# Order of work in the edge loop of a message-passing kernel: the edge matmuls ahead of the row expansion, and the one-hot mask at the end of VectorE's turn

## The chip, the cores and the metric

One core of one Trainium2 chip runs the whole program. The metric is device time in microseconds (us), the median of several runs.

## The reference

Four graph networks follow each other on 12,500 nodes of 64 features and 212,500 edges sorted by destination (gathers and sums over edges, with layer norms between them). The change lies in the third one, which has five layers. Each computes

```
h = leaky(x @ W1[l] + b1[l]) @ W2[l] + b2[l]
e = leaky(edge_attr @ We1[l] + be1[l]) @ We2[l] + be2[l]
msg = h[src] * e * dot_scale[l]
agg = segment_sum(msg, dst)
out = x + agg * res_w[l]
x = (out - mean(out)) * rsqrt(var(out) + eps) * ln_g[l] + ln_b[l]
```

The edge loop computes `e`, multiplies it by `h[src]`, and sums over `dst`.

## The kernel before

The loop in question is `hybrid_pass`; it runs once in each of the five layers. Its unit is a *work*: 7 or 8 tiles of 128 edges. A *near* work has its sources and destinations inside one cell of the node grid: 7 tiles whose source rows are taken from SBUF by matmuls with 0/1 masks, which are loaded from HBM. A *far* work has 8 tiles, whose source rows are gathered from HBM by GpSimd, eight indirect DMAs to a work, up to four works ahead. The order is near, far, near, far, and so on, with two near works in succession where a strip of cells ends: 147 near and 124 far works, 271 a pass, 1355 in all.

Each engine has one in-order queue and a function `turn`, written out by hand, that takes one piece from works of different age. With n the number of a work:

- **TensorE, turn n** (lines 1229 to 1237): `hidden_layer(n+3)` (line 1180, the first edge matmul, fp32); if n+2 is near `expand(n+2)` (line 1205, 14 matmuls in two parts of 8 and 6, which pick the source rows into a ring of two pairs of PSUM banks); `edge_features(n+2)` (lines 1188 and 1192, the second edge matmul into bank 5); `add_up(n)` (line 1217 for near and 1225 for far, the sum over destinations).
- **VectorE, the turn whose oldest work is n** (lines 1354 to 1372): `take_sums(n)` (line 1330 for far works); `multiply(n+2)` (line 1285 near, 1288 far; for two works of each strip also lines 1295 to 1307); then for a near n+3 `cell_sums(n+3, 0)` (line 1268), for a far one `one_hot(n+3)` (line 1275, the mask that `add_up(n+3)` takes); `rest_of_high(n+2)` (1313); `leaky(n+4)` (1260); for a near n+3 `cell_sums(n+3, 1)` (1268 again); `low_part(n+2)` (1318); `add_sums_of(n)` (1341, 1350).
- **ScalarE**: `high_part(n+2)` (1150), `copy_hidden(n+4)` (1145), `middle_part(n+2)` (1154).
- **SyncE** loads attributes, masks and indices, each behind a wait on TensorE's `s_hid` or `s_added`, or on landed rows.

The product is split into three bf16 parts: ScalarE copies the high part, VectorE takes the rest, ScalarE copies the middle part, VectorE takes the low part.

The waits that tie the pieces around the change together:

- `edge_features(n+3)` waits until `multiply(n+2)` has read bank 5 (`s_mult`) and until `leaky(n+3)` is done.
- `expand(n+3)` waits for its masks and for free ring banks (`s_free`, given by `cell_sums` and by `take_sums` of far works).
- `cell_sums(n+3, part)` waits for the part of `expand(n+3)` (`s_fill`).
- `multiply(n+3)` waits for `edge_features(n+3)` and, if near, for both `cell_sums(n+3)`.
- `rest_of_high` waits for ScalarE's high part, `low_part` for its middle part.
- `add_up(n)` waits for `low_part(n)` and, if far, for `one_hot(n)` and a free ring bank; `take_sums(n)` waits for `add_up(n)`.

Of the kernel before, what the change touches and what calls it, by code (L numbers as in the profile page):

```python
# [99 lines left out]
def build(nc, L, src_idx, dst_tiles, dst_groups, x_in, attr, l0_params, l1_params, l2_params,  # L100
# [9 lines left out]
    with ctx:  # L110
# [943 lines left out]
        def pair_of_banks(n):  # L1054
            return banks[:, n % 2 * 2:n % 2 * 2 + 2, :].rearrange("p b e -> p (b e)")

        def hybrid_pass(block):
# [115 lines left out]
            @block.tensor  # L1173
            def _(pe):
                def hidden_layer(w):
                    pe.wait_ge(s_attr[w.attr], w.loads * 16)
                    if not w.begins:
                        pe.wait_ge(s_act_hid, w.n)
                    for pair in range(2):
                        ins = pe.matmul(bank[4][:, pair * 2 * P:(pair + 1) * 2 * P], w1[:, pair * P:(pair + 1) * P],  # L1180
                                        attr_buf[:, w.attr, :, :].rearrange("p a e -> p (a e)"), start=True, stop=True)
                    ins.then_inc(s_hid, 1)

                def edge_features(w):
                    pe.wait_ge(s_leaky, w.n + 1)
                    if not w.begins:
                        pe.wait_ge(s_mult, w.n)
                    pe.matmul(bank[5], ones_bf, bias_parts.unsqueeze(1).broadcast_to([P, G, D]), start=True, stop=False)  # L1188
                    for half in range(2):
                        for pair in range(2):  # L1190
                            t, at = 4 * half + 2 * pair, (2 * pair + half) * P
                            ins = pe.matmul(bank[5][:, t * D:(t + 2) * D], hidden[:, w.side, at:at + P], w2,  # L1192
                                            start=False, stop=(half == 1 and pair == 1))
                    ins.then_inc(s_edge, 1)

                def expand(w):
                    pe.wait_ge(s_chunk[w.k], w.s * 16 + 16)
                    pe.sem_inc(s_turn, 1)
                    for part, cells in enumerate((range(0, 4), range(4, CELLS))):
                        pe.wait_ge(s_free, w.op + (part + 1))  # L1200
                        pe.sem_inc(s_turn, 1)
                        to = pair_of_banks(w.ring + part)
                        for j in cells:
                            for side in range(2):
                                ins = pe.matmul(to[:, j % 4 * 2 * P:j % 4 * 2 * P + 3 * D], hot_buf[:, w.k, j, side * P:(side + 1) * P],  # L1205
                                                table_parts[:, 2 * (w.k * CELLS + j) + side, :], start=(side == 0), stop=(side == 1))
                        ins.then_inc(s_fill, 1)

                def add_up(w):
                    pe.wait_ge(s_message, w.n + 3)  # L1210
                    if w.near:
                        if w.k == 0:
                            pe.wait_ge(s_strip, w.s + 1)
                        pe.sem_inc(s_turn, 1)
                        for j in range(CELLS):
                            for half in range(2):
                                ins = pe.matmul(bank[6][:, half * 3 * D:(half + 1) * 3 * D],  # L1217
                                                hot_buf[:, w.k, j, (2 + half) * P:(3 + half) * P], sent[:, w.side, j, :],
                                                start=(w.k == 0 and j == 0 and half == 0), stop=(w.k == CHUNKS - 1 and j == CELLS - 1),
                                                skip_group_check=True)  # L1220
                    else:
                        pe.wait_ge(s_hot, w.g + 1)
                        pe.wait_ge(s_free, w.op + 1)
                        for t in range(G):
                            ins = pe.matmul(pair_of_banks(w.ring)[:, 0:3 * D], group_hot[:, w.slot, t, :], sent[:, w.side, t, :],
                                            start=(t == 0), stop=(t == G - 1))
                    ins.then_inc(s_added, 1)

                def turn(w, w_later, w_ahead):
                    if w_ahead:  # L1230
                        hidden_layer(w_ahead)
                    if w_later and w_later.near:
                        expand(w_later)
                    if w_later:
                        edge_features(w_later)
                    if w:
                        add_up(w)

                pe.sem_inc(s_added, AHEAD)
                turn(None, None, work(0, 0))  # L1240
                turn(None, work(0, 0), work(0, 1))
                turn(None, work(0, 1), work(0, 2))
                with pe.Fori(0, HS // 2) as i:
                    for pos in range(TURN):
                        turn(work(i, pos), work(i, pos + 2), work(i, pos + 3))
                for pos in range(TAIL):
                    turn(work(HS // 2, pos, True), work(HS // 2, pos + 2, True), work(HS // 2, pos + 3, True))

            @block.vector
            def _(dve):  # L1250
# [22 lines left out]
                def one_hot(w):  # L1273
                    dve.wait_ge(s_added, w.n + (AHEAD - 3))
                    dve.tensor_tensor(
                        group_hot[:, w.slot, :, :], bank[7][:, 0:P].unsqueeze(1).broadcast_to([P, G, P]),
                        group_key[:, bass.ds(w.g * G, G)].unsqueeze(2).broadcast_to([P, G, P]), ALU.is_equal).then_inc(s_hot, 1)
# [31 lines left out]
                def rest_of_high(w):  # L1309
                    dve.wait_ge(s_high, w.n + 1)  # L1310
                    if not w.near:
                        dve.sem_inc(s_msg, 1)
                    dve.tensor_tensor(products[:, w.side, 0:w.tiles, :], products[:, w.side, 0:w.tiles, :],
                                      sent[:, w.side, 0:w.tiles, 0:D], ALU.subtract).then_inc(s_left, 1)

                def low_part(w):
                    dve.wait_ge(s_middle, w.n + 1)
                    dve.tensor_tensor(sent[:, w.side, 0:w.tiles, 2 * D:3 * D], products[:, w.side, 0:w.tiles, :],
                                      sent[:, w.side, 0:w.tiles, D:2 * D], ALU.subtract).then_inc(s_message, 1)

                def take_sums(w):
                    if w.near and w.k == CHUNKS - 1:
                        dve.wait_ge(s_added, w.n + (1 + AHEAD))
                        dve.wait_ge(s_acc, w.adds)
                        dve.tensor_reduce(out=strip_total, in_=bank[6][:, 0:6 * D].rearrange("p (h n d) -> p h d n", h=2, n=3),
                                          op=ALU.add, axis=AX.X).then_inc(s_strip, 1)
                    elif not w.near:
                        dve.wait_ge(s_added, w.n + (1 + AHEAD))
                        dve.wait_ge(s_acc, w.adds)
                        dve.tensor_reduce(out=far_total, in_=pair_of_banks(w.ring)[:, 0:3 * D].rearrange("p (n d) -> p d n", n=3),  # L1330
                                          op=ALU.add, axis=AX.X).then_inc(s_free, 1)
# [22 lines left out]
                def turn(w_past, w_next, w_later, w_ahead):  # L1354
                    if w_past:
                        take_sums(w_past)
                    if w_next:
                        multiply(w_next)
                    if w_later and w_later.near:
                        cell_sums(w_later, 0)  # L1360
                    elif w_later:
                        one_hot(w_later)
                    if w_next:
                        rest_of_high(w_next)
                    if w_ahead:
                        leaky(w_ahead)
                    if w_later and w_later.near:
                        cell_sums(w_later, 1)
                    if w_next:
                        low_part(w_next)  # L1370
                    if w_past:
                        add_sums_of(w_past)

# [1450 lines left out]
```

## Time and profile before

| | |
|---|---|
| median of 3 runs | 22674.76 us (22650.86 to 22728.34) |
| profiled execution, its own time | 22674.76 us |
| its span | 22672.7 us |
| TensorE matmuls busy | 12966.2 us (57%) |
| VectorE busy | 11406.3 us (50%) |
| GpSimd busy | 10006.5 us (44%) |
| ScalarE busy | 5335.2 us (24%) |
| granted TensorE clock over the span | 0.735 |

Busy times count an engine's own instructions, not its waits. Ends of TensorE's matmuls are modelled in the profile, their starts are recorded. A timeline row gives start, busy time, engine, line, operation, tiles and count, and in brackets how long the engine had been idle and what ended that. The tile called `early` in the rows is the buffer of the cell sums and far sums, `onehot` that of the products and of the mask, `hidden` that of the hidden edge layer. A releaser "remote" is a semaphore event whose source the profile doesn't name; "issue" is time in which the engine waited for nothing that the profile shows.

### The profile page before, as it was taken

Reading aid. Unit: us, or ns where it says so; the run is one execution under the profiler, and the core shown is the slowest. Engines: PE = TensorE matmul, PEld = TensorE weight load, DVE = VectorE, ACT = ScalarE, POOL = GpSimd, SP = SyncE. Lnnn points to the kernel's source line nnn. Section 1 sums busy time; section 2 is a strip of 40 time slices with the busy share of each in tenths; the row PEclk is TensorE's granted clock in tenths of the full one; section 3 lists DMA queues with packets and bytes.
Section 4 is the critical chain, followed back from the end, with each engine's and each line's share of the span. In section 5 each row is a group of like instructions: output and inputs, shape, how many; then the busy total and the mean of one; then the engine's idle time right before and its main releaser. Section 6 shows DMA issues by size and latency. Waiting matters only on the chain. (4 is left out here: it accounts for less than half of the span.)

```text
span 22672.7 us, 329567 instructions
## 1 busy us (share of the span) xinstructions
PE 12966.2 (57%) x95507; PEld 10907.3 (48%) x95507; DVE 11406.3 (50%) x19693; ACT 5335.2 (24%) x10114; POOL 10006.5 (44%) x10482
## 2 busy tenths in 40 slices
PE   0344444556455666666566666666666666666465
PEld 0222223555345555555455555555555555555454
DVE  7544544444991121212555655565566556555413
ACT  0000000111443333333222222222222222222233
POOL 0455554665014434343455454445444544455342
PEclk9656665555557777778888887878887878778777
DMA  2111111111344434343222222222222222222343
GB/s 75 35 39 39 39 39 40 51 52 49 148 176 116 117 108 115 108 115 103 71 70 69 63 70 67 70 62 70 70 66 68 70 69 64 69 70 70 82 116 90
DMA packets 1284160, 1745.76 MB, mean 77 GB/s; under 512 B 576614, under 2 KB 828390, under 8 KB 1283174
## 3 DMA queue, kind: packets, MB, share of 16 engines
q1 hardware_dynamic: 960833, 1351.53, 19.9%
q0 software_dynamic: 317440, 348.12, 7.9%
q10 hardware_dynamic: 5040, 35.13, 0.4%
q8 instruction: 493, 8.08, 0.1%
q14 instruction: 354, 2.90, 0.0%
HBM read 1425.04 MB, written 308.76 MB: 76 GB/s over the span
## 5 line engine op out<-in xcount | busy, mean ns | idle before, releaser
L1133 POOL DMA_INDIRECT rows_buf<-feature_table,idx_buf x4960 | 4909.1, 990 | 4909.7 <-DMA idx_buf<-src_idx 3013.8
L857 POOL DMA_INDIRECT rows_buf<-feature_parts,idx_buf x2176 | 2054.4, 944 | 2878.2 <-PE banks L912 1897.8
L899 PE MATMUL banks<-sums_space,tmp 128*128 128x192 bf16 x13720 | 2090.6, 277 | 1602.1 <-issue 1109.7
L869 ACT ACTIVATE sums_space<-banks 128x384 bf16<-128x384 f32 x3920 | 1638.1, 452 | 3290.6 <-PE banks L886 2316.3
L886 PE MATMUL banks<-table_parts,tmp 128*128 128x192 bf16 x13720 | 2088.1, 276 | 299.5 <-DMA tmp<-one_hots 280.9
L899 PEld LDWEIGHTS banks<-sums_space,tmp 128*128 128x128 fp8e4 x13720 | 1333.0, 109 | 1869.2 <-issue 1831.8
L1180 PE MATMUL banks<-attr_buf,params 128*128 128x256 f32 x5420 | 1776.9, 454 | 782.9 <-ACT hidden L1145 354.6
L707 POOL DMA_INDIRECT rows_buf<-attention_table,idx_buf x1664 | 1571.9, 945 | 1455.7 <-DVE parts L1447 906.0
L1268 DVE TENSOR_REDUCE early<-banks 128x256 f32<-128x768 f32 (+1 forms) x1470 | 1253.6, 853 | 1861.9 <-remote 1482.3
L1150 ACT ACTIVATE sums_space<-onehot 128x448 bf16<-128x448 f32 (+1 forms) x1355 | 814.2, 601 | 5156.9 <-DVE onehot L1288 1442.6
L1192 PEld LDWEIGHTS banks<-params,hidden 128*128 128x128 f32 x10840 | 1768.0, 231 | 106.3 <-issue 39.0
L1192 PE MATMUL banks<-params,hidden 128*128 128x128 f32 x10840 | 1773.4, 316 | 30.0 <-issue 29.4
L1520 PE MATMUL banks<-far_ident,onehot 128*128 128x512 bf16 x1664 | 924.8, 556 | 1435.4 <-DVE red L1456 908.7
L1456 DVE TENSOR_REDUCE red<-banks 128x8 f32<-128x1024 f32 x832 | 1001.3, 1222 | 1460.8 <-remote 1194.9
L1188 PE MATMUL banks<-rest,parts 128*128 128x512 bf16 x1355 | 603.8, 446 | 1753.7 <-DVEq L1304 656.7
L1180 PEld LDWEIGHTS banks<-attr_buf,params 128*128 128x128 f32 x5420 | 1105.6, 226 | 1008.5 <-ACT hidden L1145 386.5
L886 PEld LDWEIGHTS banks<-table_parts,tmp 128*128 128x128 fp8e4 x13720 | 1412.4, 111 | 338.3 <-issue 298.4
L1205 PE MATMUL banks<-table_parts,tmp 128*128 128x192 bf16 x10290 | 1201.3, 271 | 609.1 <-issue 466.6
L1580 POOL DMA_INDIRECT edge_records<-hidden,idx_buf x1120 | 1120.6, 1001 | 717.1 <-ACT hidden L1623 378.9
L1205 PEld LDWEIGHTS banks<-table_parts,tmp 128*128 128x128 fp8e4 x10290 | 1002.3, 109 | 846.1 <-issue 733.9
L947 DVE TENSOR_REDUCE sums_space<-banks 128x64 f32<-128x192 f32 x272 | 97.2, 357 | 2575.3 <-PE banks L912 2368.8
L1217 PE MATMUL banks<-sums_space,tmp 128*128 128x192 bf16 x10290 | 1147.8, 262 | 327.0 <-issue 310.8
(380 smaller groups left out, 22377.4 us busy)
## 6 DMA issues: line engine op xcount, KB each, us to landing
tmp<-one_hots SPq DMA_DIRECT2D x1715, 448.0 KB
one_hots<-tmp SPq DMA_DIRECT2D x245, 448.0 KB
attr_buf<-attr SPq DMA_DIRECT2D x760, 128.0 KB
attr_buf<-cell_attr SPq DMA_DIRECT2D x735, 128.0 KB
rows_buf<-feature_table,idx_buf POOLq DMA_INDIRECT x4960
gathered_rows<-rows_buf SPq DMA_DIRECT2D x208, 272.0 KB
rows_buf<-gathered_rows SPq DMA_DIRECT2D x208, 272.0 KB
rows_buf<-feature_parts,idx_buf POOLq DMA_INDIRECT x2176
```

The costliest lines, as they stand in the source:

```text
L707: pool.indirect_dma_start(out=slot_rows(u, t), out_offset=None, in_=source, in_offset=bass.IndirectOffsetOnAxis(ap=idx_buf[:, u, t:t + 1], ...
L857: pool.indirect_dma_start(out=far_rows[:, u, t, :], out_offset=None, in_=table3, in_offset=bass.IndirectOffsetOnAxis(ap=idx_buf[:, u, t:t ...
L869: act.activation(cell_rows[:, q, 0:width], bank[q][:, 0:width], ACT.Copy).then_inc(s_cells_sb, 1)
L886: ins = pe.matmul(bank[q][:, j % 2 * 3 * D:(j % 2 + 1) * 3 * D], hot_buf[:, k, j, side * P:(side + 1) * P], table_parts[:, 2 * (k * CELLS ...
L899: ins = pe.matmul(bank[4 + h][:, half * 3 * D:(half + 1) * 3 * D], hot_buf[:, k, j, (2 + half) * P:(3 + half) * P], cell_rows[:, q, j % 2 ...
L1133: pool.indirect_dma_start(out=edge_rows[:, u, t, :], out_offset=None, in_=table, in_offset=bass.IndirectOffsetOnAxis(ap=idx_buf[:, u, t:t ...
L1180: ins = pe.matmul(bank[4][:, pair * 2 * P:(pair + 1) * 2 * P], w1[:, pair * P:(pair + 1) * P], attr_buf[:, w.attr, :, :].rearrange("p a e ...
L1192: ins = pe.matmul(bank[5][:, t * D:(t + 2) * D], hidden[:, w.side, at:at + P], w2, start=False, stop=(half == 1 and pair == 1))
L1205: ins = pe.matmul(to[:, j % 4 * 2 * P:j % 4 * 2 * P + 3 * D], hot_buf[:, w.k, j, side * P:(side + 1) * P], table_parts[:, 2 * (w.k * CELLS ...
L1217: ins = pe.matmul(bank[6][:, half * 3 * D:(half + 1) * 3 * D], hot_buf[:, w.k, j, (2 + half) * P:(3 + half) * P], sent[:, w.side, j, :], s ...
L1268: dve.tensor_reduce(out=cell_row[:, 4 * part:4 * part + cells, :], in_=pair_of_banks(w.ring + part).rearrange("p (j n) -> p j n", j=4)[:, ...
L1580: pool.indirect_dma_start(out=records, out_offset=bass.IndirectOffsetOnAxis(ap=idx_buf[:, slot, t:t + 1], axis=0), in_=record_buf[slot][:, ...
```

## The change

On TensorE, `edge_features` of the work is done before `expand` of the same work, where it was done after it. On VectorE, `one_hot` moves from the place behind `multiply` to one behind `low_part`, ahead of `add_sums_of`. No instruction is added or removed, and every wait keeps its semaphore and value.

```
                 def turn(w, w_later, w_ahead):
                     if w_ahead:
                         hidden_layer(w_ahead)
-                    if w_later and w_later.near:
-                        expand(w_later)
                     if w_later:
                         edge_features(w_later)
+                        if w_later.near:
+                            expand(w_later)
                     if w:
                         add_up(w)
...
                         multiply(w_next)
                     if w_later and w_later.near:
                         cell_sums(w_later, 0)
-                    elif w_later:
-                        one_hot(w_later)
                     if w_next:
                         rest_of_high(w_next)
                     if w_ahead:
...
                         cell_sums(w_later, 1)
                     if w_next:
                         low_part(w_next)
+                    if w_later and not w_later.near:
+                        one_hot(w_later)
                     if w_past:
                         add_sums_of(w_past)
```

## Rows read from the trace of the kernel before

**Rows 1.** The page: busy time by engine, and the clock in 40 slices.
```profile
PE 12966.2 (57%) x95507; PEld 10907.3 (48%) x95507; DVE 11406.3 (50%) x19693; ACT 5335.2 (24%) x10114; POOL 10006.5 (44%) x10482
...
PEclk9656665555557777778888887878887878778777
```

**Rows 2.** Busy time by stretch, second of the five passes, and their sum.
```profile
12921.00:14904.00 1983.00, 1248.06 (x8592) 1061.07 (x8590) 1161.02 (x2075) 484.93 (x810) 980.19 (x989) 0.80 0.26 68
...
sum 9812.00, PE 6253.93 PEld 5287.83 DVE 5807.59 ACT 2420.43 POOL 4892.34; mean PE 1250.79 PEld 1057.57 DVE 1161.52 ACT 484.09 POOL 978.47
```

**Rows 3.** The moved mask and the cell sums, all their instructions.
```profile
L1275 DVE TENSOR_TENSOR onehot<-banks,rows_buf x620: 1202/1212/1226, 10841.4 to 21151.5; 128x1024 bf16<-128x1024 f32 x155
L1268 DVE TENSOR_REDUCE early<-banks x1470: 742/849/959, 10836.7 to 21165.4; 128x256 f32<-128x768 f32 x184
```

**Rows 4.** Groups by line in one pass, VectorE: count, busy, mean, idle before.
```profile
L1268 DVE TENSOR_REDUCE early<-banks 128x256 f32<-128x768 f32 (+1 forms) x293 | 250.0, 853 | 371.9 <-remote 288.3 <-PE banks L1205 76.4 <-issue 6.5
...
L1313 DVE TENSOR_TENSOR onehot<-onehot,sums_space 128x448 f32<-128x448 f32 (+1 forms) x269 | 174.3, 648 | 75.5 <-ACT sums_space L1150 40.4 <-issue 34.3
...
L1285 DVE TENSOR_TENSOR onehot<-banks,early 128x448 f32<-128x448 f32 x146 | 90.0, 617 | 71.3 <-remote 40.9 <-issue 29.8 <-DVEq L1377 0.6
...
L1330 DVE TENSOR_REDUCE early<-banks 128x64 f32<-128x192 f32 x124 | 43.9, 354 | 195.8 <-remote 155.3 <-PE banks L1225 27.0 <-issue 13.5
```

**Rows 5.** VectorE's waits in that pass: total, times, longest.
```profile
DVE early L1330 <- remote: 155.3, 34, 15.5
...
DVE early L1330 <- PE banks L1225: 27.0, 39, 1.2
```

**Rows 6.** Timeline of the shortest pair of works in that pass.
```profile
14878.67 0.62 DVE L1285 TENSOR_TENSOR onehot<-banks,early 128x448 f32<-128x448 f32 x1
14879.21 1.22 DVE L1275 TENSOR_TENSOR onehot<-banks,rows_buf 128x1024 bf16<-128x1024 f32 x1
14879.32 0.58 ACT L1150 ACTIVATE sums_space<-onehot 128x448 bf16<-128x448 f32 x1 [2.32 <-DVE onehot L1285]
...
14880.34 0.61 DVE L1313 TENSOR_TENSOR onehot<-onehot,sums_space 128x448 f32<-128x448 f32 x1
...
14882.09 1.32 PE L1205 MATMUL banks<-table_parts,tmp 128*128 128x192 bf16 x14
14882.14 0.35 DVE L1330 TENSOR_REDUCE early<-banks 128x64 f32<-128x192 f32 x1
14882.41 0.68 DVE L1288 TENSOR_TENSOR onehot<-banks,rows_buf 128x512 f32<-128x512 f32 x1
14883.00 0.94 DVE L1268 TENSOR_REDUCE early<-banks 128x256 f32<-128x768 f32 x1
...
14883.25 0.38 PE L1188 MATMUL banks<-rest,parts 128*128 128x512 bf16 x1
...
14884.35 1.32 PE L1217 MATMUL banks<-sums_space,tmp 128*128 128x192 bf16 x14
...
14886.76 0.61 DVE L1285 TENSOR_TENSOR onehot<-banks,early 128x448 f32<-128x448 f32 x1
```

**Rows 7.** Busy time by stretch: that pair, a low-clock stretch, a stall.
```profile
14878.60:14886.80 8.20, 7.13 (x62) 6.41 (x62) 8.16 (x16) 3.57 (x6) 0.00 (x0) 1.00 0.06 17
...
14003.50:14010.30 6.80, 4.36 (x20) 3.96 (x21) 6.05 (x14) 1.73 (x3) 1.71 (x2) 0.50 0.34 93
...
14079.90:14094.00 14.10, 0.00 (x0) 0.00 (x0) 1.29 (x2) 0.00 (x0) 8.65 (x10) 0.58 0.13 23
```

**Rows 8.** Timeline, TensorE, in the low-clock stretch.
```profile
14005.94 0.58 PE L1188 MATMUL banks<-rest,parts 128*128 128x512 bf16 x1 [3.96 <-DVEq L1304]
...
14008.03 1.48 PE L1225 MATMUL banks<-sums_space,onehot 128*128 128x192 bf16 x8
```

**Rows 9.** Timeline, VectorE, around the stall.
```profile
14080.66 0.61 DVE L1318 TENSOR_TENSOR sums_space<-onehot,sums_space 128x448 bf16<-128x448 f32 x1
14094.13 0.36 DVE L1330 TENSOR_REDUCE early<-banks 128x64 f32<-128x192 f32 x1 [12.86 <-remote]
```

More of the change, by code:

```diff
@@ L1231, in turn @@
                         hidden_layer(w_ahead)
-                    if w_later and w_later.near:
-                        expand(w_later)
                     if w_later:
                         edge_features(w_later)
+                        if w_later.near:
+                            expand(w_later)
                     if w:
@@ L1360, in turn @@
                         cell_sums(w_later, 0)
-                    elif w_later:
-                        one_hot(w_later)
                     if w_next:
@@ L1370, in turn @@
                         low_part(w_next)
+                    if w_later and not w_later.near:
+                        one_hot(w_later)
                     if w_past:
```

## The prediction

> **What bounds the kernel now.** First the page: no engine is near full, and TensorE's clock is granted at 0.5 to 0.8 in nearly every slice [rows 1]. So a time can't come from a busy sum; it comes from the order of waits. The changed lines run only in the five passes of the edge loop, so the next view is busy time by stretch, cut at the passes. They sum to 9812 us; in one of 1983 us VectorE is busy 1161, TensorE 1248, GpSimd 980, at clock 0.80 [rows 2]. A pass has 271 works (1355 in all), so a turn takes 9812 / 1355 = 7.24 us on average, a pair of near and far 14.5 us.
>
> Then the timeline of the shortest pair of a pass. From one near multiply at 14878.67 to the next at 14886.76 it takes 8.09 us [rows 6], VectorE is busy through 8.16 of 8.20 us and the clock is 1.00 with GpSimd idle [rows 7]. This is the floor: VectorE back to back. The reader is to see what TensorE does there: `expand` (L1205) starts at 14882.09, before the far multiply (L1288, 14882.41), and its first part is ready when that ends, so `cell_sums` (L1268, 14883.00) doesn't wait. Only then do the edge matmuls start (L1188, 14883.25), which need that multiply.
>
> The average pair is 6.4 us over the floor. Two things show. (a) At clock 0.50, one of its two levels (1.2 GHz), TensorE takes 2.09 us from L1188 to the next piece (14005.94 to 14008.03) [rows 8], against 1.10 us at full clock (14883.25 to 14884.35) [rows 6]. (b) There are stalls while GpSimd issues gathers: from 14079.90 to 14094.00 TensorE has no row at all, GpSimd has 10 gathers [rows 7], and VectorE stands 12.86 us in front of L1330 [rows 9], which waits for TensorE's add-up, whose matmuls had been recorded as over. So TensorE's signals come late there. (The Trainium skill, Perfetto Trace Analysis, section "Tensor Engine Instruction (MATMUL, LD_WEIGHTS)", says that a matmul's end is estimated from its size and that the semaphore follows only after PSUM has acknowledged; this gap agrees with that, and no term below uses it.)
>
> Last, VectorE's idle time by line in a pass of 147 near and 124 far works: 371.9 us in front of L1268 (2.5 us a near work), 195.8 in front of L1330 (1.6 a far work), 75.5 before L1313, 71.3 before L1285 [rows 4]. All four wait for TensorE or ScalarE. The largest one is the wait for `expand`, the piece that the change puts off.
>
> **The change part by part.** It removes and adds no instruction; busy sums stay. No DMA moves. SyncE's loads stay in their own order, but those behind `s_added` come as late as the add-up does. Two moves are to be priced.
>
> *1. `edge_features` ahead of `expand`*, in the 735 turns whose later work is near (1470 cell sums, two each [rows 3]). Before, TensorE could run `expand` while VectorE still multiplied the work ahead of it. Now the edge matmuls stand first and need that multiply's end (bank 5), so `expand` is behind multiply and edge matmuls. What is queued behind: on VectorE, `cell_sums(.,0)` holds up rest_of_high, leaky, cell_sums(.,1), low_part and the adds; on TensorE, `add_up`.
>
> In the shortest pair: the edge matmuls still start at 14883.25; `expand` would start where L1217 does now, 14884.35; its first 8 of 14 matmuls take 1.32 x 8/14 = 0.75 us; a signal takes about 0.16 us (the multiply starts at 14882.41, takes 0.68, and L1188 starts 0.84 after that start). So `cell_sums` starts at 85.26 in place of 83.00: **+2.26 us**. That is the price where VectorE bounds.
>
> Where TensorE is already late, VectorE waits for `expand` anyway. Then the edge matmuls in front add their own duration to that wait, 1.10 us at full clock and 2.09 at the low one. Something comes back: the near multiply afterwards no longer waits for the edge matmuls. Before, it could start at the later of (first part + VectorE's work between cell_sums and multiply, 14886.76 - 14883.00 = 3.76 us) and (first part + second part 0.57 + edge 1.10 = 1.67 us). The first is the later one, by 2.1 us, so at full clock nothing of the 1.10 comes back. At half clock the second is 3.3 us, still under 3.76, so the delay of that multiply is 2.09. But there TensorE's own queue may be the limit of the pair: it doubles 7.13 us of matmuls [rows 7] to about 14, over VectorE's 8.16. Then a later multiply costs nothing as long as it is done before TensorE reaches the next edge matmuls. Bounds of this term are therefore 0 and 2.26 us a turn. I take 1.10: the wait in front of L1268 is 2.5 us on average, so TensorE is the late one in most turns, which rules out the full 2.26; and the half of the time at full clock carries it while the low-clock part gives between 0 and 2.09. 735 x 1.10 = **+809 us** (bounds 0 and +1661).
>
> *2. `one_hot` behind `low_part`*, 620 times, 1.21 us each [rows 3]. Before, it ran while ScalarE made the high part: L1285 at 14878.67, mask at 79.21, ScalarE 79.32 to 79.90, L1313 at 80.34 [rows 6]. Without it L1313 can start at about 80.0, so VectorE idles 0.8 us, and the mask comes on top later: **+0.8 us** where VectorE bounds. Its new cover is the wait in front of L1330, which waits for `add_up` of the far work and not for the low part. VectorE stood there 34 + 39 = 73 times in 124 [rows 5]; those turns hide it. The others pay: 51/124 x 0.8 x 620 = **+204 us** (bounds 0 and +496). The mask itself is needed two turns later, so nobody waits for it.
>
> *3. Relief.* The gathers are a fixed amount: GpSimd is busy 980 us of a pass of 1983 with them [rows 2]. When the pass gets 9% longer, the share of TensorE's work that falls under them drops from 49 to 45%, by 8% of itself. If half of the 6.4 us over the floor is due to them (my guess; the rows bound it by 0 and all), that gives back 3.2 x 8% = 0.25 us a pair, for 620 pairs **-155 us** (bounds 0 and -310).
>
> Sum: 809 + 204 - 155 = **+858 us**. The profiled execution takes 22674.76 us (span 22672.7), which is also the median shown, so the forecast is 22,675 + 858 = 23,533, say **23,530 us (+3.8%)**. Its own range: half of terms 1 and 2 (+400 net) to 1.5 us and 0.5 us a turn (1100 + 310): 23,080 to 24,090.
>
> **Rivals.**
>
> *No change.* TensorE and the gathers set the pair, VectorE's delays fall into its idle 800 us a pass. For it: idle waits are 40% of the pass. Against it: they are waits of the same chain, and the first one gets longer. Time 22,675. (The Trainium skill, Perfetto Trace Analysis, section "Identifying the Most-Contended Engine", would have one look at the engine with the highest occupancy and speed that up first; the change leaves every occupancy as it is, so by it the time would stay. The pass shows 63% for the highest, which speaks against occupancy as the limit.)
>
> *Faster.* The signal of the edge matmuls comes before both parts of `expand`; the near multiply, 71.3 us of idle time a pass [rows 4], starts with no wait, and the delay at L1268 is absorbed because the sum of TensorE's work ahead of that multiply is the same in either order. Price: 5 x 71.3 = 357 us, so 22,320. It decides if VectorE's 3.76 us between cell_sums and multiply were shorter than `expand`'s second part and the edge matmuls, which at full clock are 1.67 us; only in stalls can it be so.
>
> *Much slower.* TensorE idles longer for the multiply, the clock falls more often, and most turns pay the full price: 735 x 2.26 + 620 x 0.8 = +2157, so 24,830. For it: the clock is 0.50 in stretches that follow a stall [rows 7]. Against it: few pairs are as short as 8.1 us, and in the others VectorE already waits.
>
> That the order isn't changed at all can't be: both queues are in order.
>
> **How the numbers follow.** Forecast 0.74, no change 0.10, faster 0.08, much slower 0.08. A measurement of this kernel tells about 0.3% (68 us) from no change. Faster 0.08, same 0.10, slower 0.82. The range reaches from just over the no-change time, 22,740, to 24,400, between the forecast's own upper end and the bound: below lie the two rivals (0.17 with the edge), above 0.05.
>
> **What would show it.** In the profile after: idle time in front of L1268 up from 372 us a pass by 150 or more; its releaser L1205, with L1188 ahead of L1205 in each turn; idle time in front of L1285 (71 us) near 0; idle in front of L1313 up from 75 us by up to 100, in front of L1330 down by about as much; counts and busy sums unchanged outside the clock's effect; each pass near 2,130 us. The prediction is wrong if L1268's wait stays and the passes keep their length (TensorE was the limit), or if a pass gets shorter, which would mean that the early edge signal was what the loop waited for.

## The result and the profile after

The changed kernel takes 23418.86 us (4 runs, 23347.6 to 23500.51), the one before 22701.55 us on the same chip: ratio 1.032, 95% interval 1.028 to 1.036, so 717 us slower. The forecast was 23,530 us, 111 us above it, with a range of 22,740 to 24,400. Run again on another occasion it was 23373.59 against 22677.82 us, ratio 1.030 (1.027 to 1.033).

Busy time by stretch, changed kernel, second of the five passes of the edge loop, and the sum of the five (columns as in [rows 2]: length, PE, PEld, DVE, ACT, POOL busy, clock, DMA share, GB/s):

```profile
13050.00:15189.00 2139.00, 1291.75 (x8580) 1099.61 (x8581) 1164.09 (x2075) 481.81 (x809) 965.65 (x987) 0.80 0.25 63
...
sum 10553.00, PE 6441.19 PEld 5481.57 DVE 5822.28 ACT 2410.23 POOL 4829.96; mean PE 1288.24 PEld 1096.31 DVE 1164.46 ACT 482.05 POOL 965.99
```

Against 9812 us [rows 2] the passes are 741 us longer; the spans of the two profiled executions differ by 703.5 us, so the passes hold the whole loss. VectorE does the same work (5822 us, was 5808) and the clock is still 0.80 to 0.81. So VectorE is waiting, and the next view says where. Groups by line of VectorE in that pass, changed kernel:

```profile
L1268 DVE TENSOR_REDUCE early<-banks 128x192 f32<-128x576 f32 (+1 forms) x293 | 250.2, 854 | 641.9 <-PE banks L1205 352.1 <-remote 259.9 <-issue 29.9
L1313 DVE TENSOR_TENSOR onehot<-onehot,sums_space 128x448 f32<-128x448 f32 (+1 forms) x270 | 175.9, 652 | 164.7 <-ACT sums_space L1150 96.9 <-issue 67.4
L1285 DVE TENSOR_TENSOR onehot<-banks,early 128x448 f32<-128x448 f32 x147 | 90.6, 617 | 30.6 <-issue 30.6
L1330 DVE TENSOR_REDUCE early<-banks 128x64 f32<-128x192 f32 x124 | 43.5, 351 | 38.4 <-remote 31.9 <-issue 3.8 <-PE banks L1225 0.8
```

Read beside [rows 4] (they were taken from 12900 to 14900; cut at the pass, L1268 has 369.4 us there and the other three lines the same): idle time in front of `cell_sums` (L1268) 372 to 642, in front of `rest_of_high` (L1313) 76 to 165, in front of the near multiply (L1285) 71 to 31, in front of `take_sums` (L1330) 196 to 38. That is +270 + 89 - 41 - 157 = +161 us, and this pass is 156 us longer (2139 against 1983). Two waits grew and two shrank. The two that grew, and the one in front of L1285 that shrank, are where the order says they should be.

One of the two shortest pairs of the third pass of the changed kernel, as a timeline, answers [rows 6]:

```profile
17374.12 0.62 DVE L1285 TENSOR_TENSOR onehot<-banks,early 128x448 f32<-128x448 f32 x1
17374.77 0.58 ACT L1150 ACTIVATE sums_space<-onehot 128x448 bf16<-128x448 f32 x1 [2.32 <-DVE onehot L1285]
...
17375.38 0.63 DVE L1313 TENSOR_TENSOR onehot<-onehot,sums_space 128x448 f32<-128x448 f32 x1 [0.64 <-ACT sums_space L1150]
...
17377.19 1.22 DVE L1275 TENSOR_TENSOR onehot<-banks,rows_buf 128x1024 bf16<-128x1024 f32 x1
17378.33 0.35 DVE L1330 TENSOR_REDUCE early<-banks 128x64 f32<-128x192 f32 x1
17378.59 0.68 DVE L1288 TENSOR_TENSOR onehot<-banks,rows_buf 128x512 f32<-128x512 f32 x1
...
17379.42 0.45 PE L1188 MATMUL banks<-rest,parts 128*128 128x512 bf16 x1 [0.38 <-DVE onehot L1288]
...
17380.59 1.32 PE L1205 MATMUL banks<-table_parts,tmp 128*128 128x192 bf16 x14
17381.45 0.96 DVE L1268 TENSOR_REDUCE early<-banks 128x256 f32<-128x768 f32 x1 [2.18 <-PE banks L1205]
...
17385.19 0.61 DVE L1285 TENSOR_TENSOR onehot<-banks,early 128x448 f32<-128x448 f32 x1
```

It lasts 11.07 us, was 8.09 (the pair that follows it takes 10.99). The chain can be read off, with the starts shortened to their last digits: multiply 78.59, edge matmuls 79.42 as soon as bank 5 is read, `expand` 80.59, `cell_sums` 81.45. That is 2.86 us from multiply to `cell_sums`, against 0.59 [rows 6]: +2.27 us (worked out beforehand: 2.26). In the other turn VectorE idles 0.64 us in front of L1313, and the time from L1285 to L1330 is 4.21 us, was 3.47: +0.74 (beforehand 0.8). A *turn*, from the start of one multiply to the start of the next, gives the same over all five passes. Of the far-to-near turns, one percent take 6.52 us or less (4.37 before, +2.15), and of the near-to-far ones 4.47 us or less (3.73 before, +0.74).

### The profile page after: what moved, and what is told of

Read it like the earlier page. It is cut to its first block and busy times, and to the rows that moved or that the text cites. A ratio compares the mean times of both kernels' runs of the same rounds, so it can differ in the third digit from the quotient of the medians.

```text
span 23376.2 us, 329567 instructions
## 1 busy us (share of the span) xinstructions
PE 13148.2 (56%) x95507; PEld 11090.2 (47%) x95507; DVE 11421.0 (49%) x19693; ACT 5323.9 (23%) x10114; POOL 9959.8 (43%) x10482
## 5 line engine op out<-in xcount | busy, mean ns | idle before, releaser
L1133 POOL DMA_INDIRECT rows_buf<-feature_table,idx_buf x4960 | 4852.9, 978 | 5615.0 <-DMA idx_buf<-src_idx 4178.9
L899 PE MATMUL banks<-sums_space,tmp 128*128 128x192 bf16 x13720 | 2085.4, 277 | 1586.8 <-issue 1114.1
L1268 DVE TENSOR_REDUCE early<-banks 128x256 f32<-128x768 f32 (+1 forms) x1470 | 1255.8, 854 | 3153.7 <-PE banks L1205 1626.2
L1188 PE MATMUL banks<-rest,parts 128*128 128x512 bf16 x1355 | 627.3, 463 | 3098.5 <-DVE onehot L1285 1024.2
L886 PE MATMUL banks<-table_parts,tmp 128*128 128x192 bf16 x13720 | 2081.9, 276 | 302.1 <-DMA tmp<-one_hots 281.2
L1180 PE MATMUL banks<-attr_buf,params 128*128 128x256 f32 x5420 | 1710.1, 443 | 670.1 <-ACT hidden L1145 435.6
L1192 PEld LDWEIGHTS banks<-params,hidden 128*128 128x128 f32 x10840 | 1910.2, 249 | 92.7 <-issue 16.4
L1192 PE MATMUL banks<-params,hidden 128*128 128x128 f32 x10840 | 1923.9, 336 | 0.0
L1150 ACT ACTIVATE sums_space<-onehot 128x448 bf16<-128x448 f32 (+1 forms) x1355 | 814.2, 601 | 4810.8 <-DVE onehot L1288 1589.3
L1188 PEld LDWEIGHTS banks<-rest,parts 128*128 128x128 bf16 x1355 | 134.9, 100 | 3631.6 <-issue 3591.2
L886 PEld LDWEIGHTS banks<-table_parts,tmp 128*128 128x128 fp8e4 x13720 | 1408.5, 111 | 336.8 <-issue 298.4
L1154 ACT ACTIVATE sums_space<-onehot 128x448 bf16<-128x448 f32 (+1 forms) x1355 | 813.3, 600 | 3052.8 <-DVE onehot L1313 1973.7
L1313 DVE TENSOR_TENSOR onehot<-onehot,sums_space 128x448 f32<-128x448 f32 (+1 forms) x1355 | 882.5, 651 | 830.9 <-ACT sums_space L1150 557.3
```

The costliest lines, as they stand in the source:

```text
L886: ins = pe.matmul(bank[q][:, j % 2 * 3 * D:(j % 2 + 1) * 3 * D], hot_buf[:, k, j, side * P:(side + 1) * P], table_parts[:, 2 * (k * CELLS ...
L899: ins = pe.matmul(bank[4 + h][:, half * 3 * D:(half + 1) * 3 * D], hot_buf[:, k, j, (2 + half) * P:(3 + half) * P], cell_rows[:, q, j % 2 ...
L1133: pool.indirect_dma_start(out=edge_rows[:, u, t, :], out_offset=None, in_=table, in_offset=bass.IndirectOffsetOnAxis(ap=idx_buf[:, u, t:t ...
L1268: dve.tensor_reduce(out=cell_row[:, 4 * part:4 * part + cells, :], in_=pair_of_banks(w.ring + part).rearrange("p (j n) -> p j n", j=4)[:, ...
```

## The experiments

Ratios are to the kernel before, run on the same chip beside each experiment. The first four ran on a chip where the kernel before takes 23225 us; between chips only ratios are compared.

**Each half alone.** e1 has only the hunk of TensorE (`edge_features` ahead of `expand`), e2 only that of VectorE (`one_hot` behind `low_part`); their diffs are those two hunks of the change.

> The TensorE half of the change alone: edge matmuls ahead of expand, mask where it was. Theory of the prediction (cell_sums delayed by the edge matmuls is the main price): term 1 less the relief, +650 us, so about 23,350 us; the shortest turn from a far multiply to the next near one grows from 4.4 us by about 2.1, the shortest from a near to a far one stays at 3.7. Rival (TensorE was late anyway, the mask carries the loss): within 100 us of before.

> The VectorE half alone: mask behind low_part, expand first as before. Theory of the prediction: +200 us (22,900), the shortest near-to-far turn from 3.7 to 4.5 us, idle time in front of L1313 up by some 90 us a pass, in front of L1330 down by about as much. Rival A: the wait in front of L1330 hides all of it, 22,700. Rival B: the mask is the main price, 23,400.

| | us | ratio (95%) | share |
|---|---|---|---|
| e1 | 23735.49 | 1.0227 (1.0208 to 1.0246) | +510 us |
| e2 | 23307.44 | 1.0047 (1.003 to 1.0064) | +82 us by the medians, 109 by the ratio |

The order on TensorE carries the loss. All rows of the edge loop in e1, and then in e2:

```profile
L1268 DVE TENSOR_REDUCE early<-banks 128x256 f32<-128x768 f32 (+1 forms) x1470 | 1257.0, 855 | 3288.5 <-remote 1634.3 <-PE banks L1205 1425.9 <-issue 227.6
L1313 DVE TENSOR_TENSOR onehot<-onehot,sums_space 128x448 f32<-128x448 f32 (+1 forms) x1355 | 878.0, 648 | 273.6 <-ACT sums_space L1150 206.9 <-issue 66.6
```

```profile
L1268 DVE TENSOR_REDUCE early<-banks 128x256 f32<-128x768 f32 (+1 forms) x1470 | 1255.5, 854 | 1842.6 <-remote 1558.6 <-PE banks L1205 224.2 <-issue 50.0
L1313 DVE TENSOR_TENSOR onehot<-onehot,sums_space 128x448 f32<-128x448 f32 (+1 forms) x1355 | 884.7, 653 | 724.3 <-ACT sums_space L1150 450.9 <-issue 268.1
```

Each half makes its own wait: in front of L1268 VectorE idles 3289 us in e1 and 1843 in e2, in front of L1313 it idles 274 us in e1 and 724 in e2. From the starts of the multiplies in the traces, one percent of the far-to-near turns take 6.52 us or less in e1 and 4.37 in e2, one percent of the near-to-far turns 3.74 in e1 and 4.47 in e2, as the theory has it. The halves add to 2.7%, a little less than the 3.0 to 3.2% of both, which were measured on other occasions.

**The first part of `expand` ahead, the second behind.**

```
-                    if w_later and w_later.near:
-                        expand(w_later)
+                    if w_later and w_later.near:
+                        expand(w_later, (0,))
                     if w_later:
                         edge_features(w_later)
+                        if w_later.near:
+                            expand(w_later, (1,))
```

> Order on TensorE: first part of expand, edge matmuls, second part of expand; mask where it was. If the loss comes from cell_sums(.,0) held up behind the edge matmuls, it is gone here: the second part has 1.2 us of VectorE work (L1313, L1260) ahead of its reader, against 1.1 us of edge matmuls, and the near multiply gets its edge signal earlier: 0 to -350 us, 22,350 to 22,700. Rival (whatever puts matmuls that need the multiply ahead of any part of expand pays their duration, also in the stretches of late signals): +300 to +400 us.

23259.41 us, ratio 1.0023 (1.0011 to 1.0034). Most of e1's loss is gone when the first cell sums no longer stand behind the edge matmuls, so it was this reader that paid: over all passes VectorE idles 3143 us in front of the first cell sums in e1 and 1621 here. But the hoped-for gain isn't there. The near multiply waits little (132 us), and the second cell sums, which stand behind the edge matmuls, wait 754 us in place of 146 in e1.

**Two banks for the edge matmuls** (the mask reads its numbers from SBUF, which frees bank 7), in the order of before (e4, run twice), with the edge matmuls first (e9), and in the full changed order (e6).

```
-                    if not w.begins:
-                        pe.wait_ge(s_mult, w.n)
-                    pe.matmul(bank[5], ones_bf, ...
+                    if not (isinstance(w.n, int) and w.n < 2):
+                        pe.wait_ge(s_mult, w.n - 1)
+                    edge = bank[(5, 7)[w.side]]
+                    pe.matmul(edge, ones_bf, ...
...
-                        group_hot[:, w.slot, :, :], bank[7][:, 0:P]...
+                        group_hot[:, w.slot, :, :], iota1[:, :]...
...
-                    e = bank[5].rearrange(...
+                    e = bank[(5, 7)[w.side]].rearrange(...
```

> Order of before, but the edge matmuls alternate between two PSUM banks (5 and 7; the mask reads its numbers from SBUF instead of bank 7), so that they wait for the multiply one work earlier. TensorE stood some 370 us a pass in front of L1188 for a multiply. Theory of the prediction (VectorE's chain is what counts at full clock, TensorE at the low one): TensorE can run ahead in the slow pairs, 0 to -300 us. Rival (waits for late signals only change their place): within 70 us of before.

> The changed order with two PSUM banks for the edge matmuls, as in e4. The edge matmuls then needn't wait for the multiply just ahead of them. If the price of the change is the chain multiply, edge matmuls, expand, cell_sums, it goes: about 1 to 1.5% over e4 (the mask's share and what is left where TensorE is late), that is at or under the kernel before. Rival (the duration of the edge matmuls in front of expand is the price, wait or no wait): 2.5 to 3% over e4, about 1% over the kernel before.

> e4 once more, beside e9 on one chip: 1.9% under the kernel before.

> Two banks for the edge matmuls, which stand ahead of expand; mask in its old place. It parts what e6 has over e4 (1.2%) into order and mask. If only the wait for the multiply made the order dear, it is 0 to 0.3% over e4. Rival (the edge matmuls' own 1.1 to 2.1 us in front of expand still counts in the slow pairs): 0.7 to 1.2% over e4.

| | us | ratio (95%) |
|---|---|---|
| e4 | 22777.42 | 0.9813 (0.9796 to 0.983) |
| e4b, the same again | 22638.08 | 0.9798 (0.9774 to 0.9823) |
| e9 | 22703.77 | 0.9817 (0.9778 to 0.9856) |
| e6 | 22535.48 | 0.9935 (0.9916 to 0.9954) |

e9 and e4b ran side by side: 66 us apart, 0.3%, with overlapping intervals. The same swap on TensorE that costs 2.3% with one bank costs little or nothing with two, and one percent of the far-to-near turns now take 4.45 us or less (4.37 in e4b, 6.52 in e1). So the price in the time is the chain (multiply, then edge matmuls, then `expand`). The edge matmuls' own duration in front of `expand` doesn't show in the time as a cost of 0.7% or more, which the rival asked for, though narrowly: by the two intervals up to some 0.6% is left open (an estimate). It does show in the waits, first e4b and then e9, all of the edge loop:

```profile
L1269 DVE TENSOR_REDUCE early<-banks 128x256 f32<-128x768 f32 (+1 forms) x1470 | 1252.2, 852 | 1794.5 <-remote 1641.7 <-PE banks L1206 123.2 <-issue 25.2
L1331 DVE TENSOR_REDUCE early<-banks 128x64 f32<-128x192 f32 x620 | 218.5, 352 | 826.7 <-remote 744.5 <-PE banks L1218 69.7 <-issue 11.7
```

```profile
L1269 DVE TENSOR_REDUCE early<-banks 128x256 f32<-128x768 f32 (+1 forms) x1470 | 1255.2, 854 | 2491.3 <-remote 1583.1 <-PE banks L1206 613.3 <-issue 292.5
L1331 DVE TENSOR_REDUCE early<-banks 128x64 f32<-128x192 f32 x620 | 217.9, 352 | 468.2 <-remote 454.1 <-PE banks L1218 13.7 <-PE banks L1226 0.5
```

(In these kernels the lines from `edge_features` on have numbers one higher.) VectorE stands 697 us longer in front of `cell_sums`, 0.95 us a near work. It gets 358 us back in front of `take_sums`, 122 in front of `rest_of_high` and 103 in front of the near multiply.

A second edit rides on the two banks: the mask reads its numbers from SBUF. No run has that edit alone; the mask takes 1220 ns in e4 and 1219 in e1, so it isn't the mask's own duration that gains.

Two banks took the changed order below the kernel before as well (e6, against 23373.59 us for the changed kernel beside it: 838 us less). e6 lies 1.2% over e4 and e9, which leaves more for the mask than e2's 0.5%; as e6 ran on another chip than they did, the size of that difference stays open.

The first matmul of `edge_features` on TensorE, all of the edge loop: the kernel before, the changed kernel, and then e4.

```profile
L1188 PE MATMUL banks<-rest,parts 128*128 128x512 bf16 x1355 | 603.8, 446 | 1753.7 <-DVEq L1304 656.7 <-DVE onehot L1285 636.2 <-issue 362.9
```

```profile
L1188 PE MATMUL banks<-rest,parts 128*128 128x512 bf16 x1355 | 627.3, 463 | 3098.5 <-DVE onehot L1285 1024.2 <-DVEq L1304 747.9 <-DVE onehot L1288 689.1
```

```profile
L1189 PE MATMUL banks<-rest,parts 128*128 128x512 bf16 x1355 | 592.2, 437 | 74.6 <-DVE hidden L1261 67.7 <-issue 5.7 <-DVE onehot L1286 0.3
```

The idle time in front of it is 1753.7 us before and 3098.5 in the changed kernel, mostly with the multiplies (and L1304, where the longer ones give their signal) named as releasers, and 74.6 in e4, which has the order of before. The Trainium skill, Perfetto Trace Analysis, section "Optimization Strategy", says to look for the gaps, find which instruction updates the semaphore waited for, and let that dependency start sooner or end faster; here the wait goes with one more bank, and e4 has the lowest ratio of all kernels of the study that compute everything.

**Two of the eight gathers of a far work**, in either order. The other six tiles of the rows keep what was in the buffer, so part of the messages is not computed from the right rows.

```
-                        for t in range(G):
+                        for t in range(2):
                             pool.indirect_dma_start(
...
-                        sp.wait_ge(s_rows[w.u], w.round * (16 * G))
+                        sp.wait_ge(s_rows[w.u], w.round * (16 * 2))
```

(VectorE's wait for the rows likewise.)

> Leaves work out: GpSimd gathers 2 of the 8 tiles of each far work of the edge loop, the other six rows of the buffer stay as they were; order of before. If TensorE's signals come late because of the gathers, most of the stretch between the average pair (14.5 us) and the floor (8.1) goes: about 3 us a pair less, some 2,000 us under the kernel before. Rival (the late signals have another cause, or the loads of masks set the pair): less than 500 us under it.

> The same two of eight gathers, in the changed order. By the theory of the prediction the pairs are then nearer to the floor, where the order costs 2.26 + 0.8 us a pair: 1,400 to 1,900 us over e7. Rival (the order costs most where signals are late): no more over e7 than the changed kernel is over the one before, 720 us, or less.

19150.52 us for e7, 3527 us under the kernel before, and 21020.18 us for e8: **1870 us more**, where the same change costs 717 us with all gathers. One pass by stretch, and its groups by line, e7:

```profile
12229.00:13493.00 1264.00, 1016.21 (x8583) 906.35 (x8582) 1146.33 (x2074) 481.40 (x810) 239.63 (x244) 0.96 0.31 88
```

```profile
L1268 DVE TENSOR_REDUCE early<-banks 128x256 f32<-128x768 f32 (+1 forms) x292 | 248.4, 851 | 27.8 <-PE banks L1205 25.5
...
L1313 DVE TENSOR_TENSOR onehot<-onehot,sums_space 128x448 f32<-128x448 f32 (+1 forms) x270 | 175.9, 652 | 3.1
...
L1330 DVE TENSOR_REDUCE early<-banks 128x64 f32<-128x192 f32 x124 | 43.6, 351 | 3.2 <-PE banks L1225 3.2
```

and the same of e8:

```profile
12601.00:14235.00 1634.00, 1119.75 (x8582) 968.32 (x8582) 1158.61 (x2074) 480.75 (x810) 241.40 (x243) 0.91 0.24 67
```

```profile
L1268 DVE TENSOR_REDUCE early<-banks 128x256 f32<-128x768 f32 (+1 forms) x292 | 249.4, 854 | 343.0 <-PE banks L1205 343.0
...
L1313 DVE TENSOR_TENSOR onehot<-onehot,sums_space 128x448 f32<-128x448 f32 (+1 forms) x270 | 175.7, 651 | 68.7 <-ACT sums_space L1150 68.6
...
L1330 DVE TENSOR_REDUCE early<-banks 128x64 f32<-128x192 f32 x124 | 43.3, 349 | 0.6
```

In e7 VectorE is busy 1146 of 1264 us, and the median turns are 4.45 us (far to near) and 3.74 (near to far), together 8.19 against the floor of 8.09. There the change has its bare price: +370 us a pass, of which 315 in front of L1268 (2.1 us for each of 147 near works) and 66 in front of L1313 (0.5 us for each of 124 far ones). The median turns grow by 2.08 and 0.81 us, which times the counts is 404 us a pass; so the fall of the clock from 0.96 to 0.91 is not needed to explain the loss. No "remote" wait is left at either line. With all gathers, 717 of 1870 us remain: waits that the kernel had anyway take in more than half.

## Why the prediction was right, and which sizes were off

- **What bounds the kernel**: right. VectorE back to back is the floor (e7), and six of eight gathers taken away shorten a pass by some 700 us (1264 against 9812 / 5 = 1962). What vanishes are above all the waits in front of L1268 and L1330, which wait for TensorE. The multiply that waits for the gathered rows hardly waited before, 5.3 us in the second pass, so late rows are not what held VectorE:

```profile
L1288 DVE TENSOR_TENSOR onehot<-banks,rows_buf 128x512 f32<-128x512 f32 x124 | 84.4, 681 | 5.3 <-remote 4.2
```

- **Price of the edge matmuls ahead, where VectorE bounds** (2.26 us): 2.27 in the pair shown, 2.15 between the shortest turns, 2.1 a near work in e8 against e7. The agreement to 0.01 us is luck: the clock in the pair shown is 0.85 and not 1.00, and `expand` starts there 1.17 us after the edge matmuls, not 1.10.
- **What of it counts on average** (1.10 us a turn, +809, with the relief +654): too much; e1 measures +510 (483 to 571 by its interval). The step that failed is "at full clock nothing of the 1.10 comes back". The first half of the argument, that a late TensorE adds the edge matmuls' own duration to the wait in front of `cell_sums`, is borne out by e9 over e4b: 0.95 us a near work. But 583 of those 697 us come back in front of `take_sums`, `rest_of_high` and the near multiply; the prediction looked at the near multiply alone. In the changed kernel itself, with one bank, the wait in front of L1268 grew by 1.8 us a near work (270 / 147), and 1.10 is neither this wait nor its net effect, but a choice between 0 and 2.26 that lay nearer to the net.
- **Mask at the end** (0.8 us where VectorE bounds, +204): the piece is right, 0.74 in the shortest turns; the sum is twice too large, e2 measures +82 to +109. I let only turns with a wait at L1330 hide it. Which other waits take it in isn't shown: e2 and the kernel before were traced on different chips.
- **Relief** (-155, on the guess that half of the 6.4 us over the floor is due to gathers): no run measures it by itself, but the guess was low. The pass of 1264 us is 9.3 us a pair, so 5.2 of the 6.4 us go with six of the eight gathers; put into the prediction's own working that gives about -255 (an estimate). The terms also overlap: a turn that waits for a late signal anyway is the same thing as relief.
- **The sum** missed by 141 us (858 against 717), and that is closer than its parts. Terms 1 and 2 were too large and the relief too small, all three of which make the sum too high: the halves measured give some 590 to 620 us. The whole change cost about 100 us more than its halves, on other occasions, and why isn't known.
- **Signs in the profile**: L1268 up by 270 us a pass (150 or more was called for), L1313 up by 89 (up to 100), passes of 2089 to 2139 us (2,130). L1285 came down to 31, not to near 0: what is left is "issue", ten waits of up to 4.0 us whose cause the profile doesn't name. L1330 fell by 157, more than L1313 rose. That `cell_sums`, held up, gives TensorE's add-up time to end would explain it; e9 over e4b, where the mask doesn't move, shows the same fall (827 to 468 us).
- **Rivals**: no change and faster fell with the run. "Faster" held that the edge signal was what the near multiply waited for; its wait did shrink, by 41 us a pass, against 270 added at L1268, and in e3, where this wait is as short, the second cell sums wait instead. Much slower (+2157, every turn at full price) is near what e8 is over e7 (+1870): with two of eight gathers most turns do pay the full price. Its other ground, that the clock would fall more often, isn't seen in the changed kernel (0.80 to 0.81 in its passes). That the clock is 0.50 in stretches that follow a stall isn't what [rows 7] show: the stretch at 0.50 lies ahead of the stall shown, and the stretch behind that stall, from 14096 to 14102, has 0.74.

## What to carry to other kernels

In a loop of hand-ordered queues, a piece that needs nothing from the partner engine belongs ahead of the piece that waits for that partner's last result; swapping them puts two durations and a signal into the chain, even with every busy time unchanged. Price such a swap at the shortest turn of the trace, then look how much of it falls into waits that are there already, at every line of the loop and not only at the next reader; here about 60% did. Where a swap hurts, look at the wait that makes the order matter: with one more PSUM bank the order was nearly free and the kernel 1.9 to 2.0% faster than it had been.

## What the runs showed of the hardware

With 2 of 8 gathers a far work, a pass takes 1264 us in place of 1962 on average, TensorE is granted 0.96 of its clock in place of 0.80, and its matmuls, 8583 in the pass, are busy 1016 in place of 1248 us. I had expected 2,000 us of the whole, it was 3527. Whether GpSimd's issuing or the transfers themselves hold back TensorE's signals was not tried and stays open. The kernel before took 22678 and 22702 us on two occasions and 23109 and 23225 on two others; that is a difference of 2.4%, as large as the whole effect of e1, so such a ratio can't be had from runs on different chips.
